# The attention output product in three single-pass parts, its bias on VectorE, and the mask of the key-value sums ahead of the queries

**Trace summary.** The page is one execution under the profiler, slowest core; times in us unless marked ns, Lnnn a source line. Parts: engine busy times, 40 slices in busy tenths (PEclk is TensorE's granted clock), DMA queues, the critical chain, the costliest instruction groups (busy, mean ns, idle before and its releaser), DMA issues.

```text
span 400.1 us, 7795 instructions
## 1 busy us (share of the span) xinstructions
PE 367.5 (92%) x2462; PEld 327.9 (82%) x2462; DVE 291.0 (73%) x744; ACT 208.3 (52%) x471; POOL 127.5 (32%) x215
## 2 busy tenths in 40 slices
PE   8999999999999899999999767999999999999791
PEld 8999989999777667777776657898999999999690
DVE  6999999999964485985453356787878788876641
ACT  6667567766663234463343423645556463655351
POOL 4001346646336500030310468062617141320301
PEclk9999989999999899999999969999999999999877
DMA  7998421102224447333511222001111100000000
GB/s 225 320 294 230 147 79 55 37 30 82 83 90 144 160 147 251 105 107 105 156 57 54 66 79 67 28 26 55 40 41 45 36 28 2 26 2 26 2 27 26
DMA packets 28567, 35.79 MB, mean 89 GB/s; under 512 B 3696, under 2 KB 25712, under 8 KB 28272
## 3 DMA queue, kind: packets, MB, share of 16 engines
q1 hardware_dynamic: 19408, 21.52, 17.9%
q0 software_dynamic: 3072, 8.39, 6.6%
q10 hardware_dynamic: 6048, 5.38, 4.0%
HBM read 22.83 MB, written 12.45 MB: 88 GB/s over the span
## 4 chain that ended last, share of the span: by engine, by line
PE 39%; DVE 37%; issue 10%; POOL 5%; ACT 5%; DMA 1%; another core or an unknown queue 1%; ACTq 0%; DVEq 0%; POOLq 0%
PE bank L414 15%; PE bank L589 8%; PE bank L610 7%; DVE st L1155 3%; POOL arena L1824 3%; DVE arena L1217 2%; PE bank L599 2%; PE bank L424 2%; PE bank L783 2%; DVE arena L1240 2%; PE bank L569 2%; DVE arena L1245 1%; PE bank L728 1%; DVE arena L1659 1%; DVE arena L1687 1%
## 5 line engine op out<-in xcount | busy, mean ns | idle before, releaser
L845 ACT ACTIVATE arena<-bank 128x256 f32<-128x256 f32 (+1 forms) x118 | 45.3, 422 | 41.0 <-PE bank L610 27.0
L1748 POOL TENSOR_TENSOR ve<-mv,eps 128x2 f32<-128x2 f32 x32 | 8.7, 271 | 170.2 <-DVE mv L1159 114.8
L589 PE MATMUL bank<-gu,arena 128*128 x156 | 53.8, 468 | 0.0
L850 ACT ACTIVATE arena<-arena,nm,rs 128x256 f32<-128x256 f32 x48 | 26.2, 596 | 39.3 <-POOL nm L1756 39.2
L610 PE MATMUL bank<-dn,arena 96*128 x156 | 41.1, 385 | 3.4 <-DVE arena L1425 3.3
L1824 POOL DMA_INDIRECT arena<-yg,ypos x32 | 31.2, 976 | 39.0 <-DMA yg<-arena 30.6
L1789 POOL DMA_INDIRECT xg<-x,pos x32 | 35.1, 1097 | 15.4 <-issue 7.3
L610 PEld LDWEIGHTS bank<-dn,arena 96*128 96x128 f32 x156 | 28.5, 190 | 13.5 <-issue 6.1
L1425 DVE COPY arena<-bank 96x256 f32<-96x256 f32 x39 | 16.3, 418 | 30.9 <-PE bank L599 28.3
L414 PE MATMUL bank<-x_hi,w1q 128*128 128x256 f32 x128 | 36.4, 307 | 1.5 <-ACT x_hi L845 1.5
L414 PE MATMUL bank<-arena 128*128 128x256 f32 (+2 forms) x192 | 34.0, 319 | 3.3 <-ACT arena L845 1.6
(11 more groups left out here) (278 smaller groups left out, 1108.1 us busy)
## 6 DMA issues: line engine op xcount, KB each, us to landing
arena<-xg SPq DMA_DIRECT2D x39, 128.0 KB, 2.1
yg<-arena ACTq DMA_DIRECT2D x39, 128.0 KB
arena<-in_xT SPq DMA_DIRECT2D x8, 256.0 KB, 4.8
x<-in_x SPq DMA_DIRECT2D x8, 256.0 KB, 4.2
out<-arena SPq DMA_DIRECT2D x8, 256.0 KB
gu<-in_w_gate SPq DMA_DIRECT2D x1, 1408.0 KB, 9.4
gu<-in_w_up SPq DMA_DIRECT2D x1, 1408.0 KB, 12.6
dn<-in_w_down SPq DMA_DIRECT2D x11, 128.0 KB, 6.4
```

What stands on the lines that cost most here:

```text
L589: last = pe.matmul(bank[BANK_GU[i % 2]][:, 0:2 * F], xtT[:, i % 2, chunk(k)], w[:, :, k, :, bass.ds(e, 1), :], start=k == 0, stop=k == KC - 1)
L845: return act.activation(dst, src, ACT.Copy)
L850: last = act.activation(dst[:, t, :], src[:, t, :], ACT.Identity, bias=nm[:, i, t:t + 1], scale=rs[:, i, t:t + 1])
```

**Old kernel.**

| what | value |
|---|---|
| time, median of 3 runs | 400.24 us (398.0 to 401.83) |
| the profiled execution's own time | 401.83 us |
| its span | 400.1 us |
| TensorE busy over the span | 92% |
| VectorE busy | 73% |
| ScalarE busy | 52% |
| GpSimd busy | 32% |
| TensorE clock granted, mean | 0.968 |
| stretch 298.8 to 318.0 (slot 3), 19.20 us | PE busy 18.47, DVE 15.51, ACT 10.76 us |
| stretch 318.0 to 336.7 (slot 4), 18.70 us | PE busy 18.34, DVE 15.54, ACT 10.81 us |

**Computes.**

```python
x = _layernorm(x + rwkv_attention(x))
x = _layernorm(x + mixture_of_experts(x))       # this is x2 in the kernel
# linear attention: 16 heads of 16
q = _heads(x @ q_w.T + q_b); k = _heads(x @ k_w.T + k_b); v = _heads(x @ v_w.T + v_b)
qp = elu(q) + 1.0
kp = elu(k) + 1.0
kv = einsum('bhsd,bhse->bhde', kp, v)
z = einsum('bhsd,bhd->bhs', qp, kp.sum(axis=2))[..., None]
attn = einsum('bhsd,bhde->bhse', qp, kv) / (z + EPS)
x = _layernorm(x + merge(attn) @ o_w.T + o_b)   # x3; o_w is wo3 below
x = _layernorm(x + ternary_ffn(x))              # x4
```

**Patch.**

- `wo3` and the turned attention are each split into a high part and a remainder. ScalarE writes `an_hi` where it wrote `anT`; VectorE writes `an_lo` in a new `an_low(s)`, which reads the turning bank. The output product is then six single-pass products to each half, without a bias product. The turning bank's next user waits for `an_low` (`z_ok`) instead of ScalarE's copy (`anT_ok`).
- The bias is added to `x2` in place by VectorE, in a new `offset(s)`, once `x2` has been turned.
- In VectorE's order `mask_kv(s)` stands ahead of `queries(s)`.
- `wo_hi` and `wo_lo` are made once, during the expert tiles, by ScalarE and GpSimd.

```diff
--- before.py
+++ after.py
@@ -101,6 +101,10 @@
         q_hi = sb("q_hi", [P, KC, C], F32R)
         q_lo = sb("q_lo", [P, KC, C], F32R)
         wo3 = sb("wo3", [P, KC, C])
+        wo_hi = sb("wo_hi", [P, KC, C], F32R)
+        wo_lo = sb("wo_lo", [P, KC, C], F32R)
+        an_hi = sb("an_hi", [P, KC, T], F32R)
+        an_lo = sb("an_lo", [P, KC, T], F32R)
         w1q = sb("w1q", [P, KC, NF * P], F32R)
         w2q = sb("w2q", [P, KC, (NF - 1) * P], F32R)
         w3q = sb("w3q", [P, NF, C], F32R)
@@ -256,7 +260,6 @@
         zr = then(NT, NH)
         fb = [at(3264, (2, T))] + [then(2, T)]
         an = then(NT, C)
-        anT = then(KC, T)
         x3 = [then(NT, C) for _ in range(2)]
         x4 = [then(NT, C) for _ in range(2)]
 
@@ -674,7 +677,8 @@
                 pe.wait_ge(x_ok[1], b + 1)
                 if b == 0:
                     pe.wait_ge(r_ok[0], B)
-                past(pe, anT_ok, b)
+                if b:
+                    pe.wait_ge(z_ok, B + b)
                 transposes(x2[b % 2], halves(BANK_TURN)).then_inc(x2Tp_ok, 1)
 
             for i in range(7, TILES):
@@ -761,7 +765,7 @@
 
             def turn_x3(b):
                 pe.wait_ge(x_ok[2], b + 1)
-                pe.wait_ge(*((x2l_ok, b + 2) if b + 1 < B else (anT_ok, b + 1)))
+                pe.wait_ge(*((x2l_ok, b + 2) if b + 1 < B else (z_ok, B + b + 1)))
                 transposes(x3[b % 2], halves(BANK_TURN)).then_inc(x3Tp_ok, 1)
 
             def key_values(s):
@@ -791,11 +795,14 @@
 
             def attention_out(s):
                 pe.wait_ge(anT_ok, s + 1)
+                pe.wait_ge(z_ok, B + s + 1)
                 if s == 0:
-                    pe.wait_ge(in_late, 32)
+                    pe.wait_ge(att_hi_ok, 3)
+                    pe.wait_ge(att_lo_ok, 3)
                 for t in range(NT):
-                    last = product(halves(BANK_O)[:, t, :], [(pick[:, :], biases[:, 2 * C:3 * C])] + [
-                        (anT[:, k, chunk(t)], wo3[:, k, :]) for k in range(KC)])
+                    last = product(halves(BANK_O)[:, t, :], [
+                        p for k in range(KC)
+                        for p in split((an_hi[:, k, chunk(t)], an_lo[:, k, chunk(t)]), (wo_hi[:, k, :], wo_lo[:, k, :]))])
                 last.then_inc(o3_ok, 1)
 
             def c_slot(s):
@@ -1001,6 +1008,9 @@
                     copy(kv_hi[:, 1, :], raw_kv[:, 1, :]).then_inc(att_hi_ok, 1)
                 if i == 6:
                     copy(q_hi[:, :, :], raw_q[:, :, :]).then_inc(att_hi_ok, 1)
+                if i == 8:
+                    act.wait_ge(in_late, 32)
+                    copy(wo_hi[:, :, :], wo3[:, :, :]).then_inc(att_hi_ok, 1)
                 if i == 7:
                     act.wait_ge(in_bias, 48)
                     copy(bias_hi[:, :], bias_raw[:, :])
@@ -1102,7 +1112,7 @@
             def copy_anT(s):
                 act.wait_ge(anTp_ok, s + 1)
                 past(act, o3_ok, s)
-                copy(anT[:, :, :], halves(BANK_TURN)).then_inc(anT_ok, 1)
+                copy(an_hi[:, :, :], halves(BANK_TURN)).then_inc(anT_ok, 1)
 
             def c_slot(s):
                 attn, ffn = s < B, 1 <= s <= B
@@ -1682,8 +1692,23 @@
                             [P, KC, HK, HEAD]), ALU.mult)
                 last.then_inc(an_ok, 1)
 
+            def offset(s):
+                dve.wait_ge(x2Tp_ok, s + 1)
+                if s == 0:
+                    dve.wait_ge(in_bias, 48)
+                dve.tensor_tensor(x2[s % 2][:, :, :], x2[s % 2][:, :, :],
+                                  bias_raw[:, 2 * C:3 * C].unsqueeze(1).broadcast_to([P, NT, C]),
+                                  ALU.add).then_inc(barg_ok, 1)
+
+            def an_low(s):
+                dve.wait_ge(anT_ok, s + 1)
+                past(dve, o3_ok, s)
+                dve.tensor_tensor(an_lo[:, :, :], halves(BANK_TURN), an_hi[:, :, :].bitcast(F32),
+                                  ALU.subtract).then_inc(z_ok, 1)
+
             def attention_residual(s):
                 dve.wait_ge(o3_ok, s + 1)
+                dve.wait_ge(barg_ok, B + s + 1)
                 dve.tensor_tensor(x3[s % 2][:, :, :], halves(BANK_O), x2[s % 2][:, :, :], ALU.add).then_inc(r_ok[2], 1)
 
             def combined(b):
@@ -1703,8 +1728,9 @@
                     x3_low(s - 1)
                 if attn:
                     query_limits(s)
+                    mask_kv(s)
                     queries(s)
-                    mask_kv(s)
+                    offset(s)
                 if ffn:
                     gate_times(s - 1, 0)
                 if attn:
@@ -1712,6 +1738,9 @@
                 if ffn:
                     f_low(s - 1, 0)
                     gate_times(s - 1, 1)
+                if attn:
+                    an_low(s)
+                if ffn:
                     f_low(s - 1, 1)
                 if s == 0:
                     combined(1)
@@ -1813,6 +1842,9 @@
             last.then_inc(att_lo_ok, 1)
             pool.wait_ge(att_hi_ok, 2)
             pool.tensor_tensor(q_lo[:, :, :], raw_q[:, :, :], q_hi[:, :, :].bitcast(F32), ALU.subtract)\
+                .then_inc(att_lo_ok, 1)
+            pool.wait_ge(att_hi_ok, 3)
+            pool.tensor_tensor(wo_lo[:, :, :], wo3[:, :, :], wo_hi[:, :, :].bitcast(F32), ALU.subtract)\
                 .then_inc(att_lo_ok, 1)
 
             def gather(b):
```

**Predicted.** VectorE and TensorE were taken to share the limit in the kernel's last part. About +0.35 us in five rounds, +0.1 in two later ones, nothing in first and last: +1.6 on 400.2, so 401.8 us, range 398.6 to 404.2.

**Outcome.** New time over old: 1.010, so slower.

The changed kernel took 404.91 us (median of 6 runs, 403.33 to 405.85), the kernel before 401.0 us in its 6 runs. The ratio is 1.010, with a 95% interval of 1.0068 to 1.0131: slower by 3.9 us, where I had forecast +1.6 us.

What follows compares the result with a forecast made beforehand.

Steps and rivals of the forecast that it cites:

- the turning bank: Later rounds: bank free only after the low part, so next block's turn 0.6 us later, residual 0.3 to 0.4 us later.
- nothing in the first: First and last rounds of the kernel's last part: no change in time, 0 us.
- a shorter output product gives nothing while VectorE is full: Later rounds: TensorE takes back about 0.5 us, VectorE doesn't; its last pieces end only 0.14 us ahead of the residual.
- the output product: On TensorE: twelve single passes take 1.44 us in place of 1.77, 0.33 us less, some 0.5 with the slow restart.
- the cost of a VectorE pass: VectorE gets two passes over 128x512, 0.69 us each, like the residual.

**Why the prediction was wrong.**

Forecast: 401.8 us on 400.2, between 398.6 and 404.2, most likely within 1%. Measured: 404.91 us against 401.0, ratio 1.010.

**The main cause.** The new VectorE pass, the low part of the turned attention, was put ahead of two things that others wait for. Slots are counted from 0, as the loop does, and a slot begins with VectorE's key pass. In the six slots in which a further block is brought in, 1 to 6, the new pass holds the one PSUM bank in which that block is turned; TensorE waited up to 1.30 us for it, ScalarE's and VectorE's work on the turned block moved with it, and so did the residual. With the attention output turned in another bank, and nothing else changed, the kernel took 402.19 us, 2.7 us less. In the first slot, slot 0, it stands, with a wait of 1.38 us for ScalarE's copy ahead of it, in front of the combining of the next batch, on which GpSimd, ScalarE and TensorE all wait. With the pass behind the combining there, and nothing else changed, the slot was 1.97 us shorter and the kernel took 403.39 us, 1.5 us less; that difference of times is not clear of the noise by itself, but made on top of the other bank the same move took the kernel from 402.19 to 398.79 us, which is (0.9996 to 1.0061 against 0.9922 to 0.9991 of the kernel before). So with both it took 398.79 us, a ratio of 0.9957 (0.9922 to 0.9991) to the kernel before: the work of the change is not what made it slow, its places are.

**Right in kind, a little small: the turning bank.** The step said that the low part would run behind the second gate product, the turn of the next x2 start 0.6 us later and the residual 0.3 to 0.4 us later. Measured in slot 4, counted from the round's key pass, the low part started at 313.89 on the clock of the kernel before, where I had 313.85. The turn came 0.75 us later, VectorE's last low part 0.70 (I had 0.45) and the residual 0.48. The rounds grew by 0.33, 0.41 and 0.46 us, then by 0.18 and 0.18; I had 0.35 and 0.1. Slot 1 grew by 0.25 us from key pass to residual, and all from there on by 1.58, 1.83 us together. My own sum has a slip here: five rounds at 0.35 and two at 0.1 make 1.95 us, not the 1.6 that I gave. The loop has four such slots (1 to 4) and two later ones, and these do make 1.6.

**Wrong: "nothing in the first" slot.** This is the step that failed. The prediction put the first slot at nothing without a reason. All its working was done on one of the later rounds, where the FFN pieces stand around the low part. In slot 0 the chain runs through GpSimd's gathers, but before these GpSimd waited for VectorE's statistics: they end at 235.69 in the kernel before, and GpSimd began at 235.77. In slot 0 there are no FFN pieces to fill VectorE's wait for the turned attention. So both the wait, 1.38 us, and the pass, 0.69, came ahead of the combining, less 0.29 us by which the division had come earlier: from key pass 0 to key pass 1 the slot went from 21.31 to 23.09 us, +1.78. With it the sum of 1.6 would have been +3.4 us, and the measured difference is +3.9.

**Wrong in part: a shorter output product gives nothing while VectorE is full.** I said that the last low part ended only 0.14 us ahead of the residual, so VectorE would take back none of it. But that counts from the recorded end, and VectorE's records overlap (320.69 + 0.43 us against a residual at 321.04): with nothing to wait for, the residual starts 0.34 us behind the start of the last low part. Before the change it started 0.57 to 0.64 us behind it, so it waited 0.23 to 0.30 us for the output product in each of slots 1 to 6. With the new product this wait is gone. In the changed kernel the turning bank ate it up. With the attention output turned in another bank the rounds are 0.36 and 0.52 us shorter than before the change. The rest, 0.11 us in slot 4 and 0.18 and 0.19 in slots 5 and 6, is the last low part coming earlier, and with the mask moved alone in the kernel before it came as much earlier or a little more (0.16, 0.20 and 0.18). How the product's share divides between the single passes and the bias taken out of it was not separated.

**Right: the output product.** Twelve single passes were to take 1.44 us in place of 1.77, some 0.5 less with the restart. They took 1.43 (319.17 to 320.60), and to the second start of the next product 1.54 in place of 2.08 us. The Trainium skill, FP8 and Floating Point Precision, TensorE Precision Notes, says that true FP32 takes four passes through the array. This trace comes near it: of the 2.08 us, the two bias products take 0.24 and the first single pass behind 0.12, so that the four plain products took 1.72 us with the restarts, 0.43 each, or 3.6 of the 0.12 us steps.

**Right: the cost of a VectorE pass.** Both new passes ran 0.68 us, as the residual's 0.69 had said. By the Trainium skill, VectorE: DVE Perf Modes, the section on the TRN2 errata of SBUF sources, an FP32 tensor_tensor of 512 elements takes (512 + 151) / 0.96 = 691 ns. This trace agrees within about 0.01 us, with a PSUM source (L1706) and without (L1699).

**The range.** It was built on one mechanism and left out what the first slot could do; with the 1.78 us of it the upper end would have been 406.0 in place of 404.2.

**What to carry to other kernels.**

When an engine gets a new pass in a shared buffer's life, two questions come before its 0.7 us: who waits for the buffer, and what stands behind the pass in the engine's fixed order while it waits for its own input. Look at the first and last slots by themselves, since the pieces that fill a wait in the steady rounds are missing there. If a change that frees one engine turns out slower, try a spare bank or another place for the new pass before taking back the work: here two such edits turned 1.0% slower into 0.4% faster. Then run the smallest part of the change alone: here the moved mask, one line, gave the same 0.4% (399.2 us, ratio 0.9955, 0.992 to 0.9989) without any of the new passes, so that the split product and the bias on VectorE earned nothing that the times show.

**What the runs showed that I had not expected.**

- The tanh of the FFN pieces on ScalarE, in the slots in which GpSimd gathers, can start well behind the products it reads. For the second tanh of slot 4 before, the last of these products starts at 311.82 and the tanh at 312.74; in slot 5, without gathers, 331.06 and 331.38. For the first tanh of slot 1 before it was 250.47 and 251.94, with the attention products just started, and in the kernel with the mask moved alone, with gathers as well, 247.58 and 247.90. So the gathers alone don't explain it. That is where slot 1 won its part of the 1.47 us. From slot 1's key pass to this first tanh it took 5.14 us before, 5.14 after, 5.82 with the low part behind the combining, 5.09 with the other bank, 4.00 with both and 3.99 with the mask alone; in slots 2 to 6 it is 3.83 to 3.85 in all six profiles. So most of what the two edits give more together than apart lies here (in the profiles 1.77 of 2.09 us). Why ScalarE starts late there was not tried, and a missing record can't be ruled out.
- TensorE's clock after slot 0 differs from profile to profile. The stretches ahead of slot 1's key pass, after the change first and then with both edits (us, busy us of PE, PEld, DVE, ACT, POOL, then granted clock, DMA share, GB/s):

```profile
242.00:248.40 6.40, 6.16 (x31) 6.19 (x32) 3.80 (x14) 2.26 (x5) 5.55 (x11) 0.54 0.22 64
```

```profile
242.00:246.10 4.10, 3.44 (x30) 3.24 (x29) 2.38 (x8) 2.25 (x5) 2.96 (x8) 1.00 0.12 32
```

The level is 1.2 GHz nearly throughout in the first and 2.4 GHz in the second; after the change TensorE had sat idle for 2.75 us before 240.12. The clock doesn't explain slot 1, though. With the low part moved behind the combining alone it was 0.66 over 242.0 to 246.5, more than after the change, and yet slot 1 took 14.46 us from key pass to residual, against 13.77 after the change and 12.37 with both edits; behind its key pass the granted clock is 1.00 in all three. With one profile of each, the cause stays open.
